# One-hots made two steps ahead, and one bias product of 33 rows in place of two

### Which function is being tuned?

```python
def _layer_norm(x, scale, offset):
    m = jnp.mean(x, axis=-1, keepdims=True)
    v = jnp.var(x, axis=-1, keepdims=True)
    return (x - m) * jax.lax.rsqrt(v + LN_EPS) * scale + offset
...
e = _layer_norm(jax.nn.gelu(edges @ w_edge + b_edge), ln_e_scale, ln_e_offset)
...
deg = jax.ops.segment_sum(jnp.ones_like(d, dtype=x.dtype), d, num_segments=n)
...
out = jax.ops.segment_sum(msg, d, num_segments=n)
```

### What was edited?

The two one-hots are made with a lead of two steps in place of one; the first of them, which waits until the count that read its buffer is done, thereby waits for the count of this step. The bias tile has 33 rows: row 0 holds the high part and row 32 the low part, the rows between are zero, and one product with a 33-row tile of ones adds both. Its preparation grows: a memset of the bias tile ahead of eight loads in place of four, and one more copy.

```diff
-        wt, bias = p.sb("wt", [D, D]), p.sb("bias", [1, B, D])
-        bias_h, bias_l, ones = p.sb("bias_h", [1, B * D], F32R), p.sb("bias_l", [1, B * D], F32R), p.sb("ones", [1, TILE], F32R)
+        wt, bias = p.sb("wt", [D, D]), p.sb("bias", [33, B, D])
+        bias_h, bias_hl, ones = p.sb("bias_h", [33, B * D], F32R), p.sb("bias_hl", [33, B * D], F32R), p.sb("ones", [33, TILE], F32R)
...
-            for b in range(B):
-                sp.dma_start(bias[:, b, :], b_edge.rearrange("(a n) -> a n", a=1)).then_inc(consts, 16)
+            sp.wait_ge(bias_split, 1)
+            for row in (0, 32):
+                for b in range(B):
+                    sp.dma_start(bias[row:row + 1, b, :], b_edge.rearrange("(a n) -> a n", a=1)).then_inc(consts, 16)
...
-                for part in (bias_l, bias_h):
-                    nc.tensor.matmul(ps_lin[b][0:TILE, :, :].rearrange("p k d -> p (k d)"), ones[:, :], part[:, :],
-                                     start=part is bias_l, stop=False, skip_group_check=True)
+                nc.tensor.matmul(ps_lin[b][0:TILE, :, :].rearrange("p k d -> p (k d)"), ones[:, :], bias_hl[:, :],
+                                 start=True, stop=False, skip_group_check=True)
...
-            pe.wait_ge(consts, 16 * (B + 1))
-            pe.wait_ge(bias_split, 3)
+            pe.wait_ge(consts, 16 * (2 * B + 1))
+            pe.wait_ge(bias_split, 6)
...
-            dve.wait_ge(consts, 16 * (B + 1))
-            nc.vector.tensor_copy(ones[:, :], K.ones[0:1, 0:TILE]).then_inc(bias_split, 1)
+            nc.vector.memset(bias[:, :, :], 0.0).then_inc(bias_split, 1)
+            nc.vector.tensor_copy(ones[:, :], K.ones[0:33, 0:TILE]).then_inc(bias_split, 1)
+            dve.wait_ge(consts, 16 * (2 * B + 1))
             nc.vector.tensor_copy(bias_h[:, :], flat).then_inc(bias_split, 1)
-            dve.wait_ge(bias_split, 2)
-            nc.vector.tensor_tensor(bias_l[:, :], flat, bias_h[:, :].bitcast(F32), ALU.subtract).then_inc(bias_split, 1)
+            dve.wait_ge(bias_split, 3)
+            nc.vector.tensor_copy(bias_hl[:, :], flat).then_inc(bias_split, 1)
+            dve.wait_ge(bias_split, 4)
+            nc.vector.tensor_tensor(bias_hl[32:33, :], flat[32:33, :], bias_h[32:33, :].bitcast(F32), ALU.subtract).then_inc(bias_split, 2)
             dve.wait_ge(cell_in, 16)
-            pipeline(dve, STEPS, [(1, one_hots(0)), (0, take_stats), (1, one_hots(1)), (0, take_moments), (-1, normalise(0)),
+            pipeline(dve, STEPS, [(2, one_hots(0)), (0, take_stats), (2, one_hots(1)), (0, take_moments), (-1, normalise(0)),
                                   (0, take_variance), (-1, normalise(1)), (-4, take_low)])
```

### Where does the old version spend its time?

How to read it: one execution, slowest core, us unless ns; L and a number is a source line. 1 busy time by engine, 2 the same in 40 slices (tenths; PEclk the granted TensorE clock), 3 DMA queues, 4 the chain that set the end, 5 groups by cost and what they waited for, 6 DMA issues and landing times. The chain is left out here.

```text
span 4165.9 us, 95951 instructions
## 1 busy us (share of the span) xinstructions
PE 3369.2 (81%) x24126; PEld 2981.9 (72%) x24126; DVE 2503.8 (60%) x7008; ACT 1678.7 (40%) x3639; POOL 1362.4 (33%) x1403
## 2 busy tenths in 40 slices
PE   1609999995988499999839999974999996099788
PEld 0406666664766199999819999971999996099666
DVE  4655555554344666666566666656666665698543
ACT  1403333332530155555405555541555553166000
POOL 0001111111000066677406766641676673000000
PEclk9555555556999799999979999987999998599899
DMA  0003444442853177777517777742777773221334
GB/s 25 1 21 119 147 145 143 140 141 91 275 187 128 38 208 214 212 215 215 141 50 215 214 212 215 213 122 66 216 213 213 214 214 107 56 92 62 120 135 157
DMA packets 468365, 615.81 MB, mean 148 GB/s; under 512 B 52756, under 2 KB 407887, under 8 KB 468171
## 3 DMA queue, kind: packets, MB, share of 16 engines
q1 hardware_dynamic: 403272, 426.45, 34.7%
q0 software_dynamic: 61280, 167.27, 14.8%
q10 hardware_dynamic: 3744, 21.28, 1.2%
HBM read 510.65 MB, written 104.16 MB: 148 GB/s over the span
## 5 line engine op out<-in xcount | busy, mean ns | idle before, releaser
L1439 POOL DMA_INDIRECT l_msg_got<-send_rows,l_msg_idx x1272 | 1217.3, 957 | 794.8 <-issue 527.0
L1534 PE MATMUL l_msg_ps<-l_w,l_msg_hid_t 128*128 128x128 f32 x4992 | 657.8, 274 | 0.0
L1574 ACT ACTIVATE l_msg_hid_t<-l_msg_ps 128x512 f32<-128x512 f32 x627 | 375.2, 598 | 641.5 <-PE l_msg_ps L1525 591.1
L1534 PEld LDWEIGHTS l_msg_ps<-l_w,l_msg_hid_t 128*128 128x128 f32 x4992 | 610.4, 191 | 0.0
L1519 PE MATMUL l_msg_ps<-l_msg_edge,l_we_h 128*128 128x256 f32 x2508 | 603.1, 303 | 0.0
L1467 DVE TENSOR_TENSOR l_msg_msg_b<-l_msg_ps,l_b 128x256 f32<-128x256 f32 x624 | 265.1, 425 | 328.0 <-PE l_msg_ps L1534 325.9
L1214 PE MATMUL l_spread_ps<-l_spread_parts,l_spread_at 125*125 125x384 bf16 x2500 | 431.0, 331 | 28.0 <-DMA l_spread_at<-a_cols 22.4
L1480 DVE TENSOR_TENSOR l_agg<-l_agg,l_msg_ps_a 125x256 f32 x627 | 264.2, 421 | 286.4 <-issue 286.4
L1519 PEld LDWEIGHTS l_msg_ps<-l_msg_edge,l_we_h 128*128 128x128 f32 x2508 | 432.9, 190 | 0.0
L1566 ACT CAST l_msg_near<-l_recv_hl 125x512 fp32r x630 | 390.6, 620 | 93.9 <-issue 36.0
L1513 PE MATMUL l_msg_ps<-ident,l_msg_got 128*128 128x128 f32 x2508 | 379.6, 274 | 43.3 <-DMA l_msg_got<-send_rows,l_msg_idx 43.3
(11 more groups left out here) (320 smaller groups left out, 5299.7 us busy)
## 6 DMA issues: line engine op xcount, KB each, us to landing
l_msg_edge<-edges SPq DMA_DIRECT2D x636, 256.0 KB
l_spread_at<-a_cols SPq DMA_DIRECT2D x75, 800.0 KB, 4.3
edges<-encode_both SPq DMA_DIRECT2D x100, 500.0 KB, 3.7
l_msg_rel_b<-rel_rows SPq DMA_DIRECT2D x636, 64.0 KB
encode_raw<-in_edge_attr SPq DMA_DIRECT2D x100, 250.0 KB
l_msg_got<-send_rows,l_msg_idx POOLq DMA_INDIRECT x1272
a_cols<-l_spread_at ACTq DMA_DIRECT2D x25, 800.0 KB, 8.3
l_spread_a<-a_rows SPq DMA_DIRECT2D x25, 782.0 KB, 8.6
```

Of the source, the lines that this page charges most:

```text
L1439: pool.indirect_dma_start(got[m][:, h, :], None, p_dram, bass.IndirectOffsetOnAxis(ap=idx[m][:, h:h + 1], axis=0)).then_inc(gathered[m], 16)
L1534: ins = nc.tensor.matmul(ps2[q][:, h, 0:D], hid_t[q][:, c, h * 128:(h + 1) * 128], M.w2[:, c, :], start=(c == 0), stop=(c == 1))
L1574: nc.scalar.activation(hid_t[q][:, :, :], ps1[q][:, :, :], ACT.Relu).then_inc(relu1, 1)
```

### How long did it take before?

| what | value |
|---|---|
| median of 3 runs | 4170.75 us (4168.24 to 4173.06) |
| profiled execution, its own time | 4167.72 us |
| its span | 4165.9 us |
| busy share of the span: TensorE, VectorE, ScalarE, GpSimd | 81%, 60%, 40%, 33% |
| mean granted TensorE clock | 0.842 |
| the changed stage, 340 to 960 us: granted clock in stretches of 20 us | 0.50 to 0.75 |

### Did it help?

The kernel now needs 5.2% less time.

| | before | after |
|---|---|---|
| median | 4171.61 us (4168.24 to 4173.06, 4 runs) | 3953.51 us (3952.25 to 3955.87, 4 runs) |
| ratio after to before, with its 95% interval | | 0.9479 (0.9463 to 0.9495) |
| span of the profiled execution | 4165.9 us | 3950.5 us |
| mean granted clock of it | 0.842 | 0.898 |
| first and last root on GpSimd, one in each step, start | 313.2 and 980.4 us | 313.6 and 766.1 us |

The kernel is 218.1 us faster. The spans differ by 215.4 us, and the last root starts 214.3 us earlier, so nearly all of it lies in the merged steps. The table's row of steps is the one to read: 2.17 us a step.

The account below looks back on a forecast made before the run. TensorE was taken to set the pace in the merged steps: 58 + 58 = 116 us from wait and bias product, about 3 us longer preparation; with a partly risen clock 155 us less, near 4015 us, range 3920 to 4078 us.

Parts of the forecast that it names:

- The wait of 0.58 us a step would go: TensorE in the merged steps: with a lead of two, the count's wait for the receivers' one-hots vanishes, 0.58 us a step.
- The new wait of the one-hots for the count of the same step: VectorE's one-hots: waiting for this step's count is harmless, since the statistics behind it wait for a later product anyway.
- One bias product less is worth 0.58 us a step: TensorE in the merged steps: the dropped bias product gives back 0.58 us, with 33 rows expected to stream like one.
- Preparation of about 3 us: Preparation ahead of the steps: about 3 us longer, an estimate from four more small loads.
- The clock would rise, but be lost again at full speed: TensorE in the merged steps: gap gone, clock rises more often from 0.50; near 4.0 us a step it may fall again.
- a mixture of low and full clock with a step of 5.1 us: Merged steps: between 5.8 us at low clock and 4.0 us at full, near 5.1 us a step, 155 us less in all.
- A floor of 4.0 us a step from VectorE: Merged steps at full clock: VectorE's 3.73 us of work become the floor, near 4.0 us a step, kernel about 3900 us.

### Why was the prediction right, and where its size was off?

The prediction said faster, near 4015 us, between 3920 and 4078 us. The kernel took 3953.5 us: direction and range held, the gain was 218 us in place of 155.

**Main cause.** The lead of two steps took the count's wait for the one-hots off TensorE, and TensorE then ran mostly at 2.4 GHz in place of 1.2: granted clock 0.92 after, 0.56 before, in the same 420 us of the trace, and 4.57 us a step in place of 6.74. With the lead alone the kernel took 3968 us, a gain of 207 us. With one wait added to the changed kernel, so that the count again waits in every step for VectorE's work on the step before, it took 4177 us (one run) at clock 0.52: TensorE's busy time on the same instructions rose from 4.27 to 5.96 us a step. With the gap of the old kernel filled by two useless products a step it took 4101 us at clock 0.80, faster than before though it did more. What in the gap lowers the clock stays open: with the lead alone TensorE was busy 20.00 us of 20 in one stretch, and its clock was 0.59.

Before the change, with idle times of 0.56 us a step, the granted clock lay at 0.50 in most stretches of 7 us and rose in a few, to 0.92 from 415 to 422 us. The Trainium skill, in "TensorE: Matmul & The Clock Gate", section "A second HAM failure mode: psum-queue depth-cycling", tells of a kernel whose frequent short idle times between groups of products made the clock go back and forth. This trace agrees in that; the stretch at 0.59 without idle time, in the kernel with the lead alone, is not of that kind.

**The wait of 0.58 us a step would go: right.** The prediction took the count's wait for its one-hots to vanish with the longer lead. It is gone from the trace: 35.5 us in the 420 before, none after. The new wait of the one-hots for the count of the same step did no harm: it shows once, 6.1 us at the start of the stage.

**One bias product less is worth 0.58 us a step: right alone, not in company.** With the bias product of 33 rows alone, and the lead of one step, the kernel took 4114.7 us, 60.9 us less than before, against 58 predicted. That it is so near is in part luck: by the traces the step fell by 0.53 us, and in that the clock had risen from 0.56 to 0.64 and the wait had grown a little, neither of which the prediction had. On top of the longer lead the product brought only 3968.15 - 3953.51 = 14.6 us by the medians, and the two ratios' intervals overlap (0.9502, 0.9486 to 0.9518, and 0.9479, 0.9463 to 0.9495). At full clock the second of the two bias products costs less. In the kernel with the lead alone they start 0.34 us apart at full clock and 0.59 us at the low one:

```profile
457.65 0.50 PE L877 MATMUL encode_ps_lin<-encode_bias_l,encode_ones 1*125 1x512 f32 x1
457.99 0.39 PE L877 MATMUL encode_ps_lin<-encode_bias_h,encode_ones 1*125 1x512 f32 x1
...
462.70 0.79 PE L877 MATMUL encode_ps_lin<-encode_bias_l,encode_ones 1*125 1x512 f32 x1
463.29 0.62 PE L877 MATMUL encode_ps_lin<-encode_bias_h,encode_ones 1*125 1x512 f32 x1
```

And most of what was saved turned into idle time. From the kernel with the lead alone to the whole change TensorE's busy time fell from 4.66 to 4.27 us a step, and its idle time rose from 0.05 to 0.30 us. Most of that is a new wait for raw edges, 20.0 us over 92 steps, which the kernel with the lead alone doesn't show. So the gains of the two halves, 207 and 61 us, don't add up to 218.

**Preparation of about 3 us: too high.** The prediction charged this for four more small loads and a copy. The count's first product starts at 306.7 us in place of 305.8 us.

**The clock would rise, but be lost again at full speed: this step failed in its size.** The prediction took a mixture of low and full clock with a step of 5.1 us, since VectorE would set the pace at full clock and TensorE would idle again. (Its sum also slips by 8 us: 5.1 us are 1.64 us less than 6.74, not 1.55.) TensorE does idle, 0.30 us a step, but the clock stayed at 0.92, and the step took 4.57 us. Before, at full clock, the count waited 1.28 us for one-hots, and 0.39 us in a step at low clock; both with six classes, in the kernel before:

```profile
709.76 1.55 PE L868 MATMUL encode_ps_c<-encode_oh_s,encode_oh_r 128*128 128x125 bf16 x6 [0.39 <-DVE encode_oh_r L946]
...
934.51 1.56 PE L868 MATMUL encode_ps_c<-encode_oh_s,encode_oh_r 128*128 128x125 bf16 x6 [1.28 <-DVE encode_oh_r L946]
```

After, TensorE's longest wait in the 420 us is 0.8 us. That this is why the clock stayed up was not tried. A rough division of the 2.17 us a step, an estimate: 0.27 us are less idle time (0.56 to 0.30 us a step), 0.58 us the bias product at the low clock, and the remaining 1.32 us the clock. The division depends on the order, as the product would be worth less at full clock.

**A floor of 4.0 us a step from VectorE: not reached.** VectorE was busy 345.3 / 92 = 3.75 us a step, as forecast, but the step took 4.57 us. VectorE still waited 0.8 us a step for the gelu. SyncE, which issues the loads and stores, also had less room: in the 420 us it waited 26.9 us for VectorE, in place of 273.3 us before. Its rows show why: start, length, line, transfer, in the changed kernel

```profile
602.06 1.12 SPq L836 DMA_DIRECT2D edges<-encode_both  x1
603.85 0.28 SPq L831 DMA_DIRECT2D encode_raw<-in_edge_attr  x1
604.44 2.25 SPq L842 DMA_DIRECT2D a_rows<-encode_a_sb  x1
607.07 0.58 SPq L836 DMA_DIRECT2D edges<-encode_both  x1
```

and in the kernel before

```profile
604.88 0.28 SPq L829 DMA_DIRECT2D encode_raw<-in_edge_attr  x1
605.44 0.65 SPq L840 DMA_DIRECT2D a_rows<-encode_a_sb  x1
609.09 0.58 SPq L834 DMA_DIRECT2D edges<-encode_both  x1
```

Issuing the store of the counts takes 2.25 us in place of 0.65 (the medians of the stretch are 2.53 and 0.75 us), at 210 GB/s in place of 143, and the next store and load stand behind it. Whether this or the loop over the gelu sets the new pace was not tried.

### What carries over to other kernels?

Where TensorE is over 90% busy and its granted clock is still half, look for a short wait that recurs in each step: it can cost several times its own length. Here the lead alone, which took away 0.56 us of waiting a step, brought 2.03 us a step (6.74 to 4.71). Find what closes the loop, and run the producer one step further ahead; and expect a saving on TensorE that was priced at the low clock to shrink once the clock is up: the bias product was worth 61 us alone and 15 us on top of the lead.

### What did the runs show of the hardware?

- Adding work to TensorE made the kernel faster: 200 products of 494 columns more, 75 us less.
- Being free of gaps was not enough for full clock. In the kernel with the lead alone TensorE was busy 20.00 us of 20 at clock 0.59. The count's short products may be part of the reason (403 ns each at clock 0.92 and 408 ns at 0.56, while the linear products went from 420 to 312 ns), but this was not tried, and neither were the transposes or the bias products in that stretch.
- The clock doesn't follow the share of idle time alone: 6.5% idle (27.2 us of 420) went with 0.92 after the change, 1.0% (4.2 us) with 0.85 in the kernel with the lead alone, 10.0% (41.9 us) with 0.64 in the kernel with the bias product alone, and 8.3% (35.0 us) with 0.56 in the kernel before.
- A product of 33 rows and 512 columns took 0.79 us at low clock and 0.49 us at full clock, as the first of the two with one row had (0.78 to 0.79 and 0.49 to 0.52 us): the rows added cost nothing that these rows show.
- The time that SyncE took to issue the store of the counts grew with the traffic: a median of 0.75 us at 143 GB/s, of 2.17 us at 204 GB/s (the lead alone) and of 2.53 us at 210 GB/s (the whole change).
